# Cross attention scores from unmasked q: keys split into an even and an odd part, two row groups in turn, two slots a step

## The chip, the cores and the metric

The kernel is one launch of a whole two-layer decoder on one core of a Trainium2 chip. The metric is the device time of that launch in microseconds. A difference of about 0.2% (some 4.4 us) can be told from none.

## The reference, cut to what matters

`x` is 16 sequences of 128 tokens with 256 features, in float32. Six sublayers are each added to `x` after a layer norm; two of them are cross attentions against the context, the second with a causal and a padding mask:

```python
x = x + mamba(ln(x));  x = x + xattn_0(ln(x), ctx, ctx);         x = x + experts_0(ln(x))
x = x + self(ln(x));   x = x + xattn_1(ln(x), ctx, ctx, masks);  x = x + experts_1(ln(x))

def xattn(Q, K, V):                      # 16 heads of 16 features, 128 queries, 128 keys
    q, k, v = heads(Q @ Wq.T + bq), heads(K @ Wk.T + bk), heads(V @ Wv.T + bv)
    s = einsum('bhqd,bhkd->bhqk', q, k) / 4       # in xattn_1: NEG where padded, + causal mask
    return heads_back(softmax(s) @ v) @ Wo.T + bo
```

The diff touches the two cross attentions and one input constant that both of them load (`side`).

## The kernel before

Six stages run one after the other: `state_space`, `cross_attention` `x0` (unmasked), `mixture`, `self_attention`, `cross_attention` `x1` (masked), `routed_experts`. Every stage ends with its own block of all engines, so nothing of a later stage begins before the stage is over.

A cross attention works in **slots**. A slot is four heads of one sequence: 16 sequences of four slots, 64 slots in all. A **unit** is two sequences, eight slots; the queries, keys and values of one unit are projected together, one unit ahead, and kept twice (`q`, `k_t` and `v` have two buffers). Features stand on the partitions, so that a head owns 16 of the 128 partitions of one of two blocks `m`. Slot `r` of a sequence has heads `8*m + 2*r + o`, with `m` and `o` 0 or 1: they lie in the partitions 32r to 32r+31 of both blocks, the even head in the first 16 of them.

Every engine runs its own list of instructions, written out by step `c`: `step(k, c)` does stage after stage of the pipeline, each for the slot that is `lag` steps back (`at(k, c, lag)`), and `ends(c, lag)` is true once per sequence. The order in `step` is the order on the engine's queue. What a step does, with D for what VectorE does with the scores:

- TensorE (`pe`): scores of slot c into bank `ps_s[c % 2]` (L973); transposes of the probabilities of slot c-2 into the single bank `ps_t` (L983); probabilities times v for slot c-3 (L997: four heads in four groups of 32 columns of the array); and once per sequence `heads_t` back (BACK, L1008), the transposes of `mixed` (HEADS_TURN, L1016) and the output projection (PROJECT, L87 to L89 into `x_p`). Once per unit, at step 3, 5 and 6 of it: the transposes of the next unit's input (`turn`, L926), the projections of k and q (`project`) and that of v (`project_v`).
- VectorE (`dve`): D is, in `x0`, the row maxima (L1215) and the subtraction (L1217, `shift_ready`); in `x1` adding the mask (L1209, `scores_taken`) and the maxima (L1212), the subtraction being GpSimd's (L898). Around D: `layer_norm` (step 3) and `take_v` (step 7) ahead of it, SCALE (L1195, L1197) ahead of it, `mixed_lo` (L1222, at PROJECT) and the addition to `x` (L1229, L1231, at ADD) behind it, then `turned_low` (L1135, step 4), `take_k` (`x1`, step 5) and `odd_heads` (steps 6 and 7).
- ScalarE (`ac`): the copy of the heads out of `ps_o` (GATHER, L1082), the copy of `ps_t` of slot c-2 (L1089), the exponential of slot c (L1094), `mixed_hi` (L1100, at HEADS_TURN), then `turned_high` (step 3), `take` (step 5) and `even_heads` (steps 6 and 7).

Scores of a head need only its 16 partitions. The kernel before makes eight copies of q for each unit, each times one column of `side` that is 1 in the 16 partitions of one head and 0 elsewhere (four by ScalarE, four by VectorE), and multiplies each with all 128 partitions of k: four matmuls of 128 rows and 128 moving columns for a slot. A float32 matmul is two passes in the trace, so a slot's scores are 8 pieces. TensorE waits for the bank's last reader alone, that of slot c-2:

```python
pe.wait_ge(taken, n + 1)     # taken: scores_taken in x1, shift_ready in x0; both start at 2
```

Of the kernel before, what the change touches and what calls it, by code (L numbers as in the profile page):

```python
# [759 lines left out]
def cross_attention(core, w, name, masked):  # L760
# [17 lines left out]
    TURN, USE, GATHER, BACK, SCALE, HEADS_TURN, PROJECT, ADD = 2, 3, 7, 8, 9, 10, 11, 13  # L778
# [4 lines left out]
    with ExitStack() as ctx:  # L783
# [11 lines left out]
        side = sb("side", [P, SIDES])  # L795
        b_scaled = sb("b_scaled", [P, KT])
        context = sb("context", [P, UB, DM])
        if masked:
# [8 lines left out]
        q_all = sb("q_all", [P, KT, UT])  # L807

        q = [[sb(f"q{i}_{h}", [P, KT, UT]) for h in range(SIDES)] for i in range(2)]
        k_t = [sb(f"k{i}", [P, KT, UT]) for i in range(2)]  # L810
# [14 lines left out]
                 "cn_low k_ready k_taken v_ready v_taken xn_ready bias_added xn_turned xn_high xn_low q_ready q_scaled "  # L825
                 "q_even q_odd scores_ready scores_taken scores_masked shift_ready probs_ready probs_turned "
# [34 lines left out]
        with nc.Block() as block:  # L861
# [45 lines left out]
            def _(pe):  # L907
# [8 lines left out]
                def turn(t, first=False):  # L916
# [3 lines left out]
                    if not first:  # L920
                        pe.wait_ge(s["v_taken"], t)
                        pe.wait_ge(s["q_scaled"], t)
# [19 lines left out]
                def project_v(t):  # L942

                    pe.wait_ge(s["k_taken"], t + 1)
# [13 lines left out]
                def step(k, c):  # L958
                    n, t, _, there = at(k, c, 0)
                    if there:  # L960

                        r, cols = c % ROWS, slice(c // ROWS % UB * SEQ, (c // ROWS % UB + 1) * SEQ)
                        i = c // US % 2
                        pe.wait_ge(taken, n + 1)
                        if c % US == 0:
                            pe.wait_ge(s["k_taken"], t + 1)
                        if c % US < ROWS:
                            pe.wait_ge(s["q_even"], ROWS * t + r + 1)
                            pe.wait_ge(s["q_odd"], ROWS * t + r + 1)
# [67 lines left out]
            def _(ac):  # L1037
# [15 lines left out]
                def take(t, i):  # L1053
                    if not masked:
                        ac.wait_ge(s["k_ready"], t + 1)
                        for m in range(KT):
                            last = nc.scalar.activation(k_t[i][:, m, :], ps_f[0][:, m * UT:(m + 1) * UT], ACT.Identity,
                                                        bias=b_k[:, m:m + 1])
                        last.then_inc(s["k_taken"], 1)
                    ac.wait_ge(s["q_ready"], t + 1)  # L1060
                    for m in range(KT):
                        last = nc.scalar.activation(q_all[:, m, :], ps_f[1][:, m * UT:(m + 1) * UT], ACT.Identity,
                                                    bias=b_scaled[:, m:m + 1], scale=HD ** -0.5)
                    last.then_inc(s["q_scaled"], 1)

                def even_heads(t, i, pairs):
                    ac.wait_ge(s["q_scaled"], t + 1)
                    for r in pairs:
                        nc.scalar.activation(q[i][2 * r][:], q_all[:], ACT.Copy,
                                             scale=side[:, 2 * r:2 * r + 1]).then_inc(s["q_even"], 1)  # L1070

                def front(t):
                    turned_high(t)
                    take(t, 0)
                    even_heads(t, 0, range(ROWS))

                def step(k, c):
                    if ends(c, GATHER):
# [5 lines left out]
                    n, _, _, there = at(k, c, TURN)  # L1084
                    if there:
# [4 lines left out]
                                             ACT.Copy).then_inc(s["probs_copied"], 1)  # L1090
                    n, t, _, there = at(k, c, 0)
# [21 lines left out]
            def _(dve):  # L1113
# [25 lines left out]
                def take_k(t, i):  # L1139
                    dve.wait_ge(s["k_ready"], t + 1)  # L1140
                    kept = keep[:, bass.ds(t * UB, UB), :].rearrange("p b t -> p (b t)")
                    for m in range(KT):
                        last = nc.vector.scalar_tensor_tensor(out=k_t[i][:, m, :], in0=ps_f[0][:, m * UT:(m + 1) * UT],
# [1580 lines left out]
```

## Time and profile before

| | |
|---|---|
| median of 3 runs | 2202.63 us (2201.84 to 2204.2) |
| the profiled execution | 2204.21 us, its span 2202.4 us |
| TensorE busy | 1681.4 us (76%) |
| VectorE busy | 1565.6 us (71%) |
| ScalarE busy | 1269.2 us (58%) |
| GpSimd busy | 807.0 us (37%) |
| D of the 64 slots of `x0` begins | 649.3 to 835.5 us |
| D of the 64 slots of `x1` begins | 1551.9 to 1753.8 us |
| mean granted TensorE clock | 0.889 of full speed |

Times inside a trace count from the start of the span. Busy time is a mean over six stages with limits of their own, so it says little here; what counts is the order of waits inside the two cross attentions. "x_s" in the trace is `ps_s` of either attention, "x_t" is `ps_t`, "x_o" `ps_o`, "x_h" `ps_h`, "x_p" `ps_p`, "x_f" `ps_f`. A row of a timeline merges like instructions in a row (their count stands behind the x); the matmuls are pipelined, so one that follows starts before the row's duration is over. PEclk 1.00 is 2.4 GHz, and the other of the two levels is 1.2 GHz.

### The profile page before, as it was taken

How to read it: one execution, taken by the hardware profiler on the slowest of the kernel's cores; microseconds unless marked ns; L12 is line 12 of the kernel's file. 1: busy time of each engine (PE TensorE's matmuls, PEld its weight loads, DVE VectorE, ACT ScalarE, POOL GpSimd, SP SyncE). 2: the span in 40 equal slices, each digit the busy share in tenths (PEclk: the TensorE clock that was granted, in tenths of full speed). 3: DMA queues.
4: the chain of work that ended last, by engine and by line, in shares of the span. 5: the costliest groups of instructions: out<-in, count | busy, mean ns of one | idle time of the engine just before them, and what ended most of it. 6: DMA issues, size and time to landing. Idle time of an engine off the chain costs nothing. (4 is left out here: it accounts for less than half of the span.)

```text
span 2202.4 us, 34290 instructions
## 1 busy us (share of the span) xinstructions
PE 1681.4 (76%) x12397; PEld 1499.1 (68%) x12397; DVE 1565.6 (71%) x2410; ACT 1269.2 (58%) x2420; POOL 807.0 (37%) x427
## 2 busy tenths in 40 slices
PE   5465757655669996999999987996888835999980
PEld 2355545554568775989999976885777725999970
DVE  3998989989957775347767565664877764677656
ACT  4576766855636664447878633332555515888860
POOL 2988887798710000240000153443333343000005
PEclk8776878777789998999999998998999967999995
DMA  5001100000010002035666329001000016666623
GB/s 180 29 30 36 33 29 29 30 29 29 19 39 11 10 6 85 24 104 197 218 223 214 113 89 315 0 0 38 13 11 10 1 58 240 222 211 208 224 90 107
DMA packets 91810, 195.70 MB, mean 89 GB/s; under 512 B 16848, under 2 KB 66640, under 8 KB 80016
## 3 DMA queue, kind: packets, MB, share of 16 engines
q1 hardware_dynamic: 73952, 165.86, 22.6%
q0 software_dynamic: 6144, 16.79, 2.4%
q10 hardware_dynamic: 11568, 11.14, 1.5%
q8 instruction: 87, 1.43, 0.3%
q14 instruction: 59, 0.48, 0.1%
HBM read 150.37 MB, written 43.38 MB: 88 GB/s over the span
## 5 line engine op out<-in xcount | busy, mean ns | idle before, releaser
L87 PE MATMUL e_u<-e_xnt_lo,e_w_hi 128*128 128x256 f32 (+1 forms) x800 | 255.5, 319 | 32.8 <-DVE e_w_lo L2209 14.6
L384 PE MATMUL m_ps_t<-ident,m_h 128*128 128x128 f32 x512 | 102.2, 365 | 219.2 <-DVE m_h L686 189.1
L87 PE MATMUL e_a<-e_w_lo,e_hid_hi 128*128 128x256 f32 x928 | 262.6, 283 | 0.0
L88 PE MATMUL e_a<-e_w_hi,e_hid_lo 128*128 128x256 f32 x928 | 262.5, 283 | 0.0
L89 PE MATMUL e_a<-e_w_hi,e_hid_hi 128*128 128x256 f32 x928 | 262.4, 283 | 0.0
L88 PE MATMUL e_u<-e_xnt_hi,e_w_lo 128*128 128x256 f32 (+1 forms) x800 | 242.9, 304 | 0.0
L89 PE MATMUL e_u<-e_xnt_hi,e_w_hi 128*128 128x256 f32 (+1 forms) x800 | 242.1, 303 | 0.0
L384 PEld LDWEIGHTS m_ps_t<-ident,m_h 128*128 128x128 f32 x512 | 81.0, 188 | 232.7 <-DVE m_h L686 201.4
L671 DVE RECIPROCAL m_quot<-m_quot 128x512 f32<-128x512 f32 x64 | 212.8, 3331 | 27.6 <-POOL m_quot L266 27.3
L1759 DVE TENSOR_TENSOR e_hid_lo<-e_hid,e_hid_hi 128x256 fp32r<-128x256 f32 (+1 forms) x216 | 108.6, 503 | 173.1 <-ACT e_hid_hi L1575 170.9
L1568 ACT ACTIVATE e_hid<-e_u,e_b 128x256 f32<-128x256 f32 (+1 forms) x216 | 115.9, 536 | 138.8 <-PE e_u L89 136.6
L87 PEld LDWEIGHTS e_u<-e_xnt_lo,e_w_hi 128*128 128x128 f32 x800 | 154.4, 193 | 45.2 <-DVE e_w_lo L2209 19.0
L87 PEld LDWEIGHTS e_a<-e_w_lo,e_hid_hi 128*128 128x128 f32 x928 | 178.1, 192 | 3.1 <-DVE e_hid_lo L1759 0.2
L88 PEld LDWEIGHTS e_a<-e_w_hi,e_hid_lo 128*128 128x128 f32 x928 | 177.9, 192 | 2.5
L89 PEld LDWEIGHTS e_a<-e_w_hi,e_hid_hi 128*128 128x128 f32 x928 | 177.8, 192 | 0.0
L560 ACT ACTIVATE m_ps_e<-m_delta,m_half_rate 128x512 f32<-128x512 f32 x128 | 83.2, 683 | 149.5 <-DVE m_h L686 149.5
L395 PEld LDWEIGHTS m_ps_y<-ident,m_ht 128*128 128x128 f32 x1024 | 160.2, 244 | 8.4 <-issue 8.3
L395 PE MATMUL m_ps_y<-ident,m_ht 128*128 128x128 f32 x1024 | 162.0, 326 | 0.0
L89 PEld LDWEIGHTS e_u<-e_xnt_hi,e_w_hi 128*128 128x128 f32 x800 | 154.5, 193 | 5.8
L88 PEld LDWEIGHTS e_u<-e_xnt_hi,e_w_lo 128*128 128x128 f32 x800 | 155.1, 194 | 2.9
L686 DVE TENSOR_TENSOR_SCAN m_h<-m_decay,m_ps_e 128x1024 f32<-128x1024 f32 x64 | 146.3, 2286 | 2.2
L295 POOL TENSOR_TENSOR m_wb<-m_den,m_quot 128x2048 f32<-128x2048 f32 x32 | 144.9, 4529 | 2.5
(391 smaller groups left out, 4760.0 us busy)
## 6 DMA issues: line engine op xcount, KB each, us to landing
e_raw<-in_e_W SPq DMA_DIRECT2D x90, 1024.0 KB, 4.8
m_b_all<-m_rows SPq DMA_DIRECT2D x32, 512.0 KB, 3.7
regions<-zeros SPq DMA_DIRECT2D x1, 16384.0 KB, 53.5
sorted_out<-e_block_out ACTq DMA_DIRECT2D x42, 256.0 KB, 2.2
e_block_in<-regions SPq DMA_DIRECT2D x23, 256.0 KB, 3.2
e_b<-in_e_b SPq DMA_DIRECT2D x45, 128.0 KB, 5.0
sorted_in<-zeros SPq DMA_DIRECT2D x1, 4864.0 KB, 18.2
e_block_in<-sorted_in SPq DMA_DIRECT2D x19, 256.0 KB, 5.3
```

What stands on the lines that cost most here:

```text
L87: nc.tensor.matmul(out, lh, rl, start=first, stop=False, skip_group_check=skip)
L88: nc.tensor.matmul(out, ll, rh, start=False, stop=False, skip_group_check=skip)
L89: return nc.tensor.matmul(out, lh, rh, start=False, stop=last, skip_group_check=skip)
L295: nc.gpsimd.tensor_tensor(wb[:, at].rearrange("p k c t -> p k (c t)"), den[:, at].rearrange("p k c t -> p k (c t)"), quot[:, at].rearrange ...
L384: last = nc.tensor.transpose(ps_t[:, b // 2, left:left + P], h[:, at, k, c, b * P:(b + 1) * P], ident[:])
L395: last = nc.tensor.matmul(ps_y[:, c, b * P:(b + 1) * P], ht[:, j % 2, b, c * P:(c + 1) * P], ident[:], start=(n == 0 and b == 0), stop=(n ...
L560: last = nc.scalar.activation(ps_e[:, c, :], delta[:, g % 2, c, :], ACT.Tanh, scale=half_rate[:, c, n:n + 1])
L671: nc.vector.reciprocal(quot[:, at, c, :], quot[:, at, c, :]).then_inc(s["half_inverted"], 1)
L686: nc.vector.tensor_tensor_scan(h[:, at, k].rearrange("p c t -> p (c t)"), a, e, 0.0, ALU.mult, ALU.add).then_inc(s["state_ready"], 1)
L1568: nc.scalar.activation(hid[:, m % HID, cols], ps_u[m % UP][:, cols], ACT.Relu, bias=b_1[:, weight_set(n) % 4, f:f + 1]).then_inc(s["hid_re ...
L1759: nc.vector.tensor_tensor(hid_lo[:, m % RING, cols], hid[:, m % HID, cols], hid_hi[:, m % RING, cols].bitcast(F32), ALU.subtract).then_inc ...
```

## The change

q is no longer masked: one ScalarE pass per block writes q and its bias (`take_q`). The keys are written twice instead, as an even part (times a column of `side` that is 1/4 in the even heads' partitions) by ScalarE, `keys_even`, and an odd part by VectorE, `keys_odd`, side by side in `k_t`. The two parts of a block are one moving operand of 256 columns, and 32 partitions of q are the weights. TensorE does scores only in even steps, for slots c and c+1 at once, in turn between their two groups of 32 rows and their two banks; it waits for the readers of both banks. The lags of GATHER, BACK, SCALE, HEADS_TURN, PROJECT and ADD are one less, and ScalarE's copy of `ps_t` stands ahead of the copy of the heads.

```diff
-    TURN, USE, GATHER, BACK, SCALE, HEADS_TURN, PROJECT, ADD = 2, 3, 7, 8, 9, 10, 11, 13
+    TURN, USE, GATHER, BACK, SCALE, HEADS_TURN, PROJECT, ADD = 2, 3, 6, 7, 8, 9, 10, 12
...
-        q_all = sb("q_all", [P, KT, UT])
-        q = [[sb(f"q{i}_{h}", [P, KT, UT]) for h in range(SIDES)] for i in range(2)]
-        k_t = [sb(f"k{i}", [P, KT, UT]) for i in range(2)]
+        q = [sb(f"q{i}", [P, KT, UT]) for i in range(2)]
+        k_all = sb("k_all", [P, KT, UT]) if masked else None
+        k_t = [sb(f"k{i}", [P, KT * UB, 2, SEQ]) for i in range(2)]
...
                 def project_v(t):
-                    pe.wait_ge(s["k_taken"], t + 1)
+                    if masked:
+                        pe.wait_ge(s["k_taken"], t + 1)
+                    else:
+                        pe.wait_ge(s["k_even"], t + 1)
+                        pe.wait_ge(s["k_odd"], t + 1)
...
-                    if there:
-                        r, cols = c % ROWS, slice(c // ROWS % UB * SEQ, (c // ROWS % UB + 1) * SEQ)
+                    if there and c % 2 == 0:
+                        cols = slice(c // ROWS % UB * SEQ, (c // ROWS % UB + 1) * SEQ)
                         i = c // US % 2
-                        pe.wait_ge(taken, n + 1)
+                        pe.wait_ge(taken, n + 2)
...
                         for m in range(KT):
-                            for o in range(2):
-                                j = 2 * m + o
-                                last = nc.tensor.matmul(ps_s[c % 2][:, j * SEQ:(j + 1) * SEQ],
-                                                        q[i][2 * r + o][:, m, cols], k_t[i][:, m, cols],
-                                                        start=True, stop=True)
-                        last.then_inc(s["scores_ready"], 1)
+                            for bank in range(2):
+                                r = c % ROWS + bank
+                                pair = slice(2 * r * HD, 2 * (r + 1) * HD)
+                                keys = k_t[i][pair, m * UB + c // ROWS % UB, :, :].rearrange("p o t -> p (o t)")
+                                last = nc.tensor.matmul(ps_s[bank][:, m * 2 * SEQ:(m + 1) * 2 * SEQ], q[i][pair, m, cols],
+                                                        keys, start=True, stop=True)
+                                if m == KT - 1:
+                                    last.then_inc(s["scores_ready"], 1)
...
+                def keys_even(t, i):
+                    if masked:
+                        ac.wait_ge(s["k_taken"], t + 1)
+                        nc.scalar.activation(k_t[i][:, :, 0, :], k_all[:].rearrange("p k (b t) -> p (k b) t", t=SEQ),
+                                             ACT.Copy, scale=side[:, 0:1]).then_inc(s["k_even"], 1)
+                    else:
+                        ac.wait_ge(s["k_ready"], t + 1)
+                        for m in range(KT):
+                            last = nc.scalar.activation(k_t[i][:, m * UB:(m + 1) * UB, 0, :],
+                                                        ps_f[0][:, m * UT:(m + 1) * UT].rearrange("p (b t) -> p b t", t=SEQ),
+                                                        ACT.Identity, bias=b_even[:, m:m + 1], scale=side[:, 0:1])
+                        last.then_inc(s["k_even"], 1)
...
                     if ahead(c, 5):
-                        take(t + 1, (c // US + 1) % 2)
-                    for half in range(2):
-                        if ahead(c, 6 + half):
-                            even_heads(t + 1, (c // US + 1) % 2, (2 * half, 2 * half + 1))
+                        keys_even(t + 1, (c // US + 1) % 2)
+                        take_q(t + 1, (c // US + 1) % 2)
...
+                def keys_odd(t, i):
+                    if masked:
+                        dve.wait_ge(s["k_taken"], t + 1)
+                        nc.vector.tensor_scalar(k_t[i][:, :, 1, :], k_all[:].rearrange("p k (b t) -> p (k b) t", t=SEQ),
+                                                side[:, 1:2], None, ALU.mult).then_inc(s["k_odd"], 1)
+                    else:
+                        dve.wait_ge(s["k_even"], t + 1)
+                        for m in range(KT):
+                            last = nc.vector.tensor_scalar(
+                                k_t[i][:, m * UB:(m + 1) * UB, 1, :],
+                                ps_f[0][:, m * UT:(m + 1) * UT].rearrange("p (b t) -> p b t", t=SEQ),
+                                b_k[:, m:m + 1], side[:, 1:2], ALU.add, ALU.mult)
+                        last.then_inc(s["k_odd"], 1)
...
                     if masked and ahead(c, 5):
-                        take_k(t + 1, (c // US + 1) % 2)
-                    for half in range(2):
-                        if ahead(c, 6 + half):
-                            odd_heads(t + 1, (c // US + 1) % 2, (2 * half, 2 * half + 1))
+                        take_k(t + 1)
+                    if ahead(c, 5):
+                        keys_odd(t + 1, (c // US + 1) % 2)
```

## Rows read from the trace of the kernel before

**Rows 1.** Stretches of `x0`, `x1`, and a pause: length, busy (count) by engine, PEclk.

```profile
700.00:750.00 50.00, 45.64 (x454) 39.46 (x455) 36.50 (x76) 32.01 (x60) 2.54 (x2) 1.00 0.04 11
...
1600.00:1650.00 50.00, 44.77 (x430) 38.81 (x429) 38.96 (x75) 26.12 (x50) 18.61 (x17) 0.97 0.04 11
1634.00:1640.00 6.00, 5.08 (x38) 4.62 (x42) 1.45 (x4) 3.17 (x7) 2.28 (x2) 0.72 0.10 32
```

**Rows 2.** Timeline, TensorE, one unit of `x0`: start, duration, what ran, idle before.

```profile
741.91 0.39 PE L87 MATMUL x_p<-x_lo,x_mixed_hi 128*128 128x256 f32 x1 [0.74 <-DVE x_mixed_lo L1222]
...
742.73 1.05 PE L973 MATMUL x_s<-x_k,x_q 128*128 128x128 f32 x8
...
753.77 1.06 PE L973 MATMUL x_s<-x_k,x_q 128*128 128x128 f32 x8
754.67 0.60 PE L983 MATMUL x_t<-ident,x_shifted 128*128 128x128 f32 x4
755.20 0.43 PE L997 MATMUL x_o<-x_probs_t,x_v 128*32 128x128 f32 x8
755.55 0.66 PE L1008 MATMUL x_h<-ident,x_heads_t 128*128 128x128 f32 x4
...
757.82 0.39 PE L87 MATMUL x_f<-x_cnt_lo,x_hi 128*128 128x256 f32 x1
...
760.78 1.05 PE L973 MATMUL x_s<-x_k,x_q 128*128 128x128 f32 x8
...
762.75 0.36 PE L87 MATMUL x_f<-x_lo,x_cnt_hi 128*128 128x256 f32 x1
...
767.96 1.05 PE L973 MATMUL x_s<-x_k,x_q 128*128 128x128 f32 x8
```

**Rows 3.** Timeline, VectorE, the same unit.

```profile
741.45 0.41 DVE L1222 TENSOR_TENSOR x_mixed_lo<-x_p,x_mixed_hi 128x256 fp32r<-128x256 f32 x1
741.78 0.87 DVE L1151 TENSOR_SCALAR x_q<-x_q_all,x_side 128x512 f32<-128x512 f32 x2
...
747.42 0.41 DVE L1229 TENSOR_TENSOR x_stream<-x_stream,x_p 128x256 f32 x1
...
748.32 0.68 DVE L1215 TENSOR_REDUCE x_top<-x_s 128x4 f32<-128x512 f32 x1
...
754.87 0.69 DVE L1215 TENSOR_REDUCE x_top<-x_s 128x4 f32<-128x512 f32 x1 [2.84 <-PE x_s L973]
...
756.20 0.68 DVE L1135 TENSOR_TENSOR x_cnt_lo<-x_f,x_cnt_hi 128x512 fp32r<-128x512 f32 x1
...
757.39 0.24 DVE L1195 RECIPROCAL x_inv_sum<-x_h 128x16 f32<-128x16 f32 x1
...
764.46 0.76 DVE L1157 TENSOR_TENSOR x_v<-x_f,x_b_v 128x256 f32<-128x256 f32 x2 [0.38 <-PE x_f L89]
```

**Rows 4.** Timeline, ScalarE, the same unit.

```profile
755.30 0.60 ACT L1089 ACTIVATE x_probs_t<-x_t 128x512 f32<-128x512 f32 x1 [0.68 <-PE x_t L983]
756.31 0.63 ACT L1094 ACTIVATE x_shifted<-x_shifted 128x512 f32<-128x512 f32 x1 [0.41 <-DVE x_shifted L1217]
...
760.06 0.82 ACT L1057 ACTIVATE x_k<-x_f,x_b_k 128x256 f32<-128x256 f32 x2
```

**Rows 5.** Timeline, TensorE, units of `x1`.

```profile
1634.92 0.53 PE L997 MATMUL x_o<-x_probs_t,x_v 128*32 128x128 f32 x8 [1.86 <-ACT x_heads_t L1082]
...
1653.18 1.05 PE L973 MATMUL x_s<-x_k,x_q 128*128 128x128 f32 x8
...
1678.43 0.43 PE L997 MATMUL x_o<-x_probs_t,x_v 128*32 128x128 f32 x8 [1.52 <-ACT x_heads_t L1082]
...
1679.60 1.05 PE L973 MATMUL x_s<-x_k,x_q 128*128 128x128 f32 x8
```

**Rows 6.** Timeline, GpSimd and then ScalarE, in `x1`.

```profile
1644.44 1.04 POOL L898 TENSOR_TENSOR x_shifted<-x_masked_s,x_top 128x512 f32<-128x512 f32 x1 [2.16 <-DVE x_top L1212]
...
1645.52 0.63 ACT L1094 ACTIVATE x_shifted<-x_shifted 128x512 f32<-128x512 f32 x1 [2.08 <-POOL x_shifted L898]
```

More of the change, by code:

```diff
@@ L794, in cross_attention @@
         b_v, b_o = sb("b_v", [P, DM]), sb("b_o", [P, DM])
-        side = sb("side", [P, SIDES])
-        b_scaled = sb("b_scaled", [P, KT])
+        side = sb("side", [P, 2])
+        b_even = sb("b_even", [P, KT])
         context = sb("context", [P, UB, DM])
@@ L1051, in turned_high @@
                                              ACT.Copy).then_inc(s[high], 1)
-                def take(t, i):
-                    if not masked:
+                def keys_even(t, i):
[4 more added lines that the diff above has]
+                    else:
@@ L1060, in take, with take_q @@
+                        last.then_inc(s["k_even"], 1)
+                def take_q(t, i):
                     ac.wait_ge(s["q_ready"], t + 1)
                     for m in range(KT):
[L1062 to L1070, printed above, removed]
+                        last = nc.scalar.activation(q[i][:, m, :], ps_f[1][:, m * UT:(m + 1) * UT], ACT.Identity,
+                                                    bias=b_q[:, m:m + 1])
+                    last.then_inc(s["q_taken"], 1)
@@ L1072, in front @@
                 def front(t):
                     turned_high(t)
-                    take(t, 0)
-                    even_heads(t, 0, range(ROWS))
+                    keys_even(t, 0)
+                    take_q(t, 0)
                 def step(k, c):
+                    n, _, _, there = at(k, c, TURN)
+                    if there:
+                        ac.wait_ge(s["probs_turned"], ROWS + n + 1)
+                        ac.wait_ge(s["heads_ready"], n + 1)
+                        nc.scalar.activation(probs_t[:, c % 2, :], ps_t[:],
+                                             ACT.Copy).then_inc(s["probs_copied"], 1)
@@ L1083, in step @@
                                              ACT.Copy).then_inc(s["heads_copied"], 1)
-                    n, _, _, there = at(k, c, TURN)
-                    if there:
-                        ac.wait_ge(s["probs_turned"], ROWS + n + 1)
-                        ac.wait_ge(s["heads_ready"], n + 1)
-                        nc.scalar.activation(probs_t[:, c % 2, :], ps_t[:],
-                                             ACT.Copy).then_inc(s["probs_copied"], 1)
                     n, t, _, there = at(k, c, 0)
@@ L1137, in turned_low, with take_k @@
                                                 ALU.subtract).then_inc(s[done], 1)
-                def take_k(t, i):
+                def take_k(t, first=False):
                     dve.wait_ge(s["k_ready"], t + 1)
+                    if not first:
+                        dve.wait_ge(s["k_even"], t)
                     kept = keep[:, bass.ds(t * UB, UB), :].rearrange("p b t -> p (b t)")
                     for m in range(KT):
-                        last = nc.vector.scalar_tensor_tensor(out=k_t[i][:, m, :], in0=ps_f[0][:, m * UT:(m + 1) * UT],
+                        last = nc.vector.scalar_tensor_tensor(out=k_all[:, m, :], in0=ps_f[0][:, m * UT:(m + 1) * UT],
                                                               scalar=b_k[:, m:m + 1], in1=kept, op0=ALU.add,
@@ L1146, in take_k @@
                     last.then_inc(s["k_taken"], 1)
-                def odd_heads(t, i, pairs):
-                    dve.wait_ge(s["q_scaled"], t + 1)
-                    for r in pairs:
-                        nc.vector.tensor_scalar(q[i][2 * r + 1][:], q_all[:], side[:, 2 * r + 1:2 * r + 2], None,
-                                                ALU.mult).then_inc(s["q_odd"], 1)
+                def keys_odd(t, i):
[11 more added lines that the diff above has]
+                        last.then_inc(s["k_odd"], 1)
                 def take_v(t, i):
@@ L1167, in front @@
                     split_low(core, dve, [t[:] for t in raw], split, s["w_high"], s["w_low"])
-                    nc.vector.tensor_scalar(b_scaled[:], b_q[:], HD ** -0.5, None, ALU.mult).then_inc(s["side_set"], 1)
+                    nc.vector.tensor_scalar(b_even[:], b_k[:], side[:, 0:1], None, ALU.mult).then_inc(s["side_set"], 1)
                     turned_low(t)
@@ L1177, in front @@
                         dve.wait_ge(s["mask_ready"], 2)
-                        take_k(t, 0)
-                    odd_heads(t, 0, range(ROWS))
+                        take_k(t, True)
+                    keys_odd(t, 0)
                     dve.wait_ge(s["ones_set"], 1)
@@ L2659, in constants @@
 def constants():
-    at = {"side": np.kron(np.eye(P // 16), np.ones((16, 1))).astype(np.float32)}
+    at = {"side": np.kron(np.tile(np.eye(2), (4, 1)), np.full((16, 1), 16 ** -0.5)).astype(np.float32)}
     at["e1_upper"] = np.triu(np.ones((P, P), np.float32), 1)
```

16 lines of the change are left out of this document (6 added, 10 removed).

## The prediction, made before the changed kernel ran

> **What bounds the kernel now.** I read the page's slices first, to find the two attentions; then the busy times of stretches in each [rows 1]; then the timeline of each engine through one unit [rows 2 to 5]; last who waited for whom. In `x0` TensorE is busy 45.6 of 50 us while VectorE and ScalarE are busy 36.5 and 32.0 [rows 1]. One unit, from scores of its slot 0 to the same of the next, takes 767.96 - 742.73 = 25.2 us [rows 2]. What TensorE issues in it, from start to start in [rows 2]: scores of a slot (S) 754.67 - 753.77 = 0.90; its four transposes (T) 0.53; probabilities times v (PV) 0.35; the heads back (XH) 0.5, taken like T; PROJECT 742.73 - 741.91 = 0.82; HEADS_TURN two pieces of 0.11; `turn` eight such, 0.9; `project` 760.78 - 757.82 = 2.96; `project_v`, half as many pieces, 1.5. The sum is 8 x 1.78 + 2 x (0.5 + 0.82 + 0.22) + 0.9 + 2.96 + 1.5 = 22.7 us, so TensorE waits only 2.5 us a unit, 0.74 of it ahead of PROJECT for VectorE's `mixed_lo` [rows 2]. `x0` is TensorE's.
>
> In `x1` a unit takes 1679.60 - 1653.18 = 26.4 us [rows 5] for the same 22.7 of work. Of the 3.7 us of waits, two are PV's for ScalarE: 1.86 at step 3 and 1.52 at step 7 [rows 5]. The row names the copy of the heads. On ScalarE's queue the copy of `ps_t` of slot c-2 stands behind that one, and both stand behind the exponential of slot c-1, which waits for GpSimd (1.04 us, then ScalarE had been idle for 2.08) [rows 6]. After one of these pauses the granted clock fell: 0.72 over 6 us is 3.4 us at 1.2 GHz [rows 1, 5], which halves the speed of TensorE and so costs it 1.7 us. There are three such stretches in `x1`, of which one stands in the rows, and none in `x0` between its first scores and its last.
>
> **The change, part by part.** *The masks.* Four passes of VectorE (two took 0.87 us [rows 3]) and four of ScalarE go in each unit. Neither engine is the limit; what they delay are steps 6 and 7. Nothing is booked for it beyond what the walk below gives.
>
> *The scores.* A slot's 8 pieces of 128 columns take 0.11 each. A pair of slots now has four matmuls of two passes and 256 columns: 8 passes of 2 x 0.11 = 0.22. If the two row groups do not overlap, that is 1.78 us, what two slots took before, and nothing is won. If they do, it is 4 x 0.22 = 0.89. No row shows row groups side by side. The nearest are the column groups of PV: 8 pieces of as many columns as those of S are over in 0.35 instead of 0.90 [rows 2], so groups of the array do run side by side here. I take 0.89 and keep 1.78 for the range. A change of shape costs something: T ahead of PV takes 0.53 and not 4 x 0.11, so I add 0.09: 0.98 a pair. TensorE's sum falls to 22.7 - 7.2 + 3.9 = 19.4 us a unit.
>
> *The handover.* This is what the change pays. Before, S of slot c waited for D of slot c-2, and ran under D of slot c-1. Now it waits for both readers, and VectorE has no scores until the pair is done. Last piece to D is 754.87 - 754.67 = 0.20 [rows 2, 3], so D of the first slot begins 1.15 us (0.98 + 0.20, rounded down) after the pair does. Only work of VectorE after the second D or ahead of the next first one covers this; that between the two D does not, and queued behind the waiting S stand T and PV of older slots, which ScalarE waits for.
>
> So I walk through one unit of `x0`, pair by pair, from S to the next S. D lasts 1.33 to the next instruction and 1.44 to where ScalarE starts [rows 3, 4].
> - Slots 0, 1: D, ADD (748.32 - 747.42 = 0.90 [rows 3]), D: 1.15 + 1.33 + 0.90 + 1.44 = 4.8. TensorE has 3.5 us to do and stands still for 1.3.
> - Slots 2, 3: PROJECT is now at step 2, and waits for `mixed_lo`, behind D of slot 2: 1.15 + 1.33 + 0.46 (741.45 to 741.91 [rows 2, 3]) = 2.9, while TensorE was done with S, T and PV at 1.9. Then 0.82 + 0.53 + 0.35 + 0.5 + 0.9 for PROJECT, T, PV, XH, `turn`: 6.0.
> - Slots 4, 5: `project` waits for the first `turned_low`: 1.15 + 1.33 + 0.90 + 0.68 = 4.1 [rows 3], and lasts 2.96: 7.0.
> - Slots 6, 7: D of slot 5 is over at 1.15 + 1.33 + 0.90 + 1.19 (both `turned_low`, 756.20 to 757.39) + 1.44 = 6.0 of the pair before. On ScalarE the exponential, `mixed_hi` and `keys_even` (like the two rows of 0.82 [rows 4]) end at 7.7; `keys_odd`, two passes like `take_v`'s 0.76 [rows 3], ends at 8.5, which makes D of slot 6 late by 0.3. Then `mixed_lo` at 3.2, PROJECT to 4.1, v ready 764.46 - 762.75 = 1.70 later at 5.8, `take_v` to 6.6, D of slot 7: 8.0.
>
> Sum 25.8 against 25.2: `x0` gets slower, +0.6 for each of six full units, +4. The first unit has little other work to hide the handover (+1.5), the last has neither `take_v` nor `project` (+0.5), and its tail is one step shorter (-1). `x0`: +5.
>
> `x1` differs in three things. The bank is free after the first instruction of D, so the turnaround is 0.7 shorter; the pauses of 1.86 and 1.52 go, since the copy of `ps_t` stands ahead of the copy of the heads, and GATHER meets no PROJECT in its step; and `keys_odd` reads SBUF, in time. Pairs: 1.15 + 1.33 + 0.90 + 0.72 + 0.2 (SCALE, not quite covered) = 4.3; 6.2 (0.2 more than in `x0`, `mixed_hi` being behind an exponential that waits for GpSimd); 7.0; 1.15 + 1.33 + 0.46 + 0.82 + 1.70 + 0.8 + 0.72 = 7.0. Sum 24.5 against 26.4: -1.9 for six units, -11.5. The three stretches at the lower clock go with the pauses, -4.5. First and last unit and tail: -3. `x1`: -19.
>
> Net -14 us. The profiled execution took 2204.2 and lies 1.6 above the median; 2204.2 - 14 = 2190.2, and I forecast 2190 for the median.
>
> A rule of the Trainium skill bears on the scores (TensorE: Matmul & The Clock Gate, Part 3, "Packing small matmuls"): matmuls in distinct groups of 32 rows run concurrently, four of 512 columns measured 3.07 times as fast. Two groups at its ratio of 0.77 a group would be an estimate of 1.78 / 1.54 = 1.16 us for a pair instead of 0.98, which adds at most 0.2 in 64 pairs, 12 us, and gives 2202, between the forecast and the first rival below; no run here shows it yet. Against the change stands another (TensorEngine Tiling, "Key Properties"): changing the tiling mode drains the array. This case's trace agrees for columns, with 0.53 against 0.44.
>
> **Rivals.**
> - *The row groups take turns* (the other side). Bank 0 is complete after the sixth pass, 1.33 instead of 0.89: 0.44 later in 64 pairs, +28: 2218. TensorE's own sum is not what decides then. It turns from gain to loss where bank 0 is ready 14 / 64 = 0.22 us later than I take it, at 1.1 us. For it: every full-height piece in the rows runs alone. Against it: PV.
> - *The clock falls in `x0`.* The pause of 1.3 us in the first pair lies among T and PV of 0.35 to 0.53 [rows 2]; a pause of 1.86 ended in half speed in `x1`, three times, while the equal pauses of other units did not [rows 5]. Once in each of eight units at 1.5 is +12: 2202.
> - *TensorE keeps the pace.* If the waits stayed at 2.5 and 3.7 us a unit and the saved 3.3 came off whole, both attentions would lose 8 x 3.3 and `x1` its slow clock: -57, 2147. For it: TensorE's 91% in `x0`. Against it: the wait for two readers. Anything below 2175 counts here.
> - *Nothing moves*: the gains and losses of the two attentions cancel within 4 us.
>
> **How the numbers follow.** Forecast 0.46, with its own range 2178 to 2199; turns 0.22; clock 0.14; pace 0.12; nothing 0.06. Faster by over 0.2% (below 2198.2): 0.44 + 0.12 + 0.03 + 0.01 = 0.60. Within: 0.02 + 0.08 + 0.05 = 0.15. Slower: 0.22 + 0.03 = 0.25. The range reaches up to the turns, 2219, and down to 2166, part of the pace.
>
> **What would show it.** Right: in `x0` VectorE waits for scores about 1.1 us in pairs 0 to 3, PROJECT waits about 1 us at steps 2 and 6, a unit of 25.8; in `x1` no wait of 1.5 us or more at PV, a unit of 24.5, PEclk 1.00 throughout; S of a pair over in about 1 us. Wrong: S of a pair over in 1.8 us; PEclk below 1 in `x0`; a unit of `x0` near 22, with VectorE's waits covered.

## The result, and the profile after

The changed kernel takes 2217.53 us (median of four runs, 2213.59 to 2218.94) against 2203.09 for the kernel before beside it: ratio 1.0061, 95% interval 1.0044 to 1.0077. It is slower by 0.6%; 2190 was forecast, and the time lies just inside the range. The profiled execution is the fastest of the four: 2213.59 us with a span of 2211.8, against 2202.4 before, so 9.4 us are to be found in it.

Where D of the 64 slots begins tells which attention they are in. The rows of these starts are many, so the table has the differences: from D of slot 0 of a unit to the same of the next (us), and the whole stretch from the first D to the last.

| | units 0 to 6 | first D to last |
|---|---|---|
| `x0` before | 19.05, 24.97, 25.24, 25.23, 25.22, 25.22, 25.13 | 186.2 |
| `x0` after | 27.55, 26.76, 27.47, 30.56, 27.47, 27.33, 27.22 | 212.1 |
| `x1` before | 21.84, 26.28, 26.41, 27.93, 26.41, 27.96, 26.46 | 201.8 |
| `x1` after | 23.61, 24.57, 24.86, 24.72, 24.71, 24.48, 24.37 | 186.8 |

`x0` lost 25.9 us where 5 were booked, `x1` won 15.0 where 19 were; everything outside these two stretches is 1.5 shorter. First the stretches of the changed kernel, in the columns of [rows 1]: the first unit of `x0`, its middle, a place inside it, and the middle of `x1`.

```profile
650.00:667.00 17.00, 15.82 (x82) 11.28 (x83) 7.34 (x13) 7.34 (x13) 1.27 (x1) 0.50 0.05 16
700.00:750.00 50.00, 41.25 (x346) 30.13 (x346) 31.59 (x65) 24.60 (x47) 2.55 (x2) 0.90 0.04 11
752.00:756.00 4.00, 3.44 (x16) 3.45 (x17) 0.50 (x2) 0.69 (x2) 0.00 (x0) 0.57 0.00 0
1600.00:1650.00 50.00, 42.51 (x397) 30.88 (x397) 37.07 (x74) 26.17 (x51) 19.09 (x18) 1.00 0.04 12
```

The last number but two is PEclk. In the first unit it is 0.50, which is 1.2 GHz throughout; in the middle of `x0` it is 0.90 where [rows 1] had 1.00; in `x1` it is 1.00 where they had 0.97. The granted clock was at 1.2 GHz in nine stretches of `x0`: 17.1 us from 650.1 on, 6.8 us from 735.4 on, and seven of 3.4 us, from 680.8, 708.1, 752.5, 766.1, 793.4, 820.7 and 848.0 on. The kernel before had none there. In `x1` there is one, of 10.2 us in the first unit, where before had three of 3.4.

TensorE's timeline in the first unit of `x0`, after:

```profile
650.21 2.08 PE L978 MATMUL x_s<-x_k,x_q 32*128 32x256 f32 x8 [2.83 <-DVE x_shifted L1231]
652.22 1.11 PE L988 MATMUL x_t<-ident,x_shifted 128*128 128x128 f32 x4
654.11 1.09 PE L988 MATMUL x_t<-ident,x_shifted 128*128 128x128 f32 x4 [0.78 <-ACT x_probs_t L1089]
...
657.61 2.08 PE L978 MATMUL x_s<-x_k,x_q 32*128 32x256 f32 x8
```

The second pair's scores had to wait 2.83 us for VectorE's readers (the handover, with nothing else to do yet), and from there on everything takes twice as long: S of a pair 652.22 - 650.21 = 2.01 us, T 1.11 on the row instead of 0.66. The kernel before has no wait over 0.71 us in its first unit.

TensorE's timeline through one unit of `x0`, after, to be read against [rows 2]:

```profile
720.06 1.13 PE L978 MATMUL x_s<-x_k,x_q 32*128 32x256 f32 x8
721.12 0.66 PE L988 MATMUL x_t<-ident,x_shifted 128*128 128x128 f32 x4
721.71 0.43 PE L1002 MATMUL x_o<-x_probs_t,x_v 128*32 128x128 f32 x8
723.47 0.39 PE L87 MATMUL x_p<-x_lo,x_mixed_hi 128*128 128x256 f32 x1 [1.33 <-DVE x_mixed_lo L1236]
...
728.04 1.13 PE L978 MATMUL x_s<-x_k,x_q 32*128 32x256 f32 x8 [0.79 <-DVE x_shifted L1231]
...
730.45 0.66 PE L988 MATMUL x_t<-ident,x_shifted 128*128 128x128 f32 x4 [0.33 <-ACT x_probs_t L1089]
...
733.04 1.13 PE L978 MATMUL x_s<-x_k,x_q 32*128 32x256 f32 x8 [1.22 <-DVE x_shifted L1231]
...
736.01 0.58 PE L87 MATMUL x_p<-x_lo,x_mixed_hi 128*128 128x256 f32 x1 [0.89 <-DVE x_mixed_lo L1236]
...
737.45 1.06 PE L988 MATMUL x_t<-ident,x_shifted 128*128 128x128 f32 x4
...
739.93 1.06 PE L926 MATMUL x_f<-ident,x_context 128*128 128x128 f32 x4
740.79 1.06 PE L926 MATMUL x_f<-ident,x_xn 128*128 128x128 f32 x4
741.78 1.33 PE L978 MATMUL x_s<-x_k,x_q 32*128 32x256 f32 x8
```

Read from above: a pair's 8 passes take 721.12 - 720.06 = 1.06 us, as forecast within 0.1; TensorE waits at PROJECT (1.33, 0.89) and for the readers of both banks (0.79, 1.22), as the walk had it; and behind the pause of 1.22, within that of 0.89, the clock falls (at 735.4), so that T takes 1.06 instead of 0.66 on the row. That is in the middle of the unit's work. From the first pair of slots 0 and 1 to the next (728.04 to 733.04) it is 5.0 us, where the walk had 4.8.

VectorE's timeline at the start of the same unit, after:

```profile
720.76 0.99 DVE L1162 TENSOR_SCALAR x_k<-x_f,x_b_k,x_side 128x256 f32<-128x256 f32 x2 [1.88 <-ACT x_k L1066]
721.67 0.68 DVE L1229 TENSOR_REDUCE x_top<-x_s 128x4 f32<-128x512 f32 x1
722.39 0.69 DVE L1231 TENSOR_TENSOR x_shifted<-x_s,x_top 128x512 f32<-128x512 f32 x1
723.00 0.41 DVE L1236 TENSOR_TENSOR x_mixed_lo<-x_p,x_mixed_hi 128x256 fp32r<-128x256 f32 x1
```

`keys_odd` delays D of slot 6, and PROJECT's `mixed_lo` stands behind that D. TensorE was done at 722.1 and gets it at 723.4.

TensorE's timeline in `x1`, after, against [rows 5]:

```profile
1624.91 1.13 PE L978 MATMUL x_s<-x_k,x_q 32*128 32x256 f32 x8
...
1627.90 0.66 PE L988 MATMUL x_t<-ident,x_shifted 128*128 128x128 f32 x4 [0.91 <-ACT x_probs_t L1089]
...
1632.52 0.39 PE L87 MATMUL x_p<-x_lo,x_mixed_hi 128*128 128x256 f32 x1 [1.16 <-DVE x_mixed_lo L1236]
...
1645.90 0.39 PE L87 MATMUL x_p<-x_lo,x_mixed_hi 128*128 128x256 f32 x1 [0.89 <-DVE x_mixed_lo L1236]
```

After the first unit, which has a wait of 2.10 us for the readers, no pause of 1.5 us is left, none lies at PV, and the clock holds.

### The profile page after: what moved, and what is told of

It is laid out like the page before. It is cut to its first block and busy times, and to the rows that moved or that the text cites. A ratio compares the mean times of both kernels' runs of the same rounds, so it can differ in the third digit from the quotient of the medians.

```text
span 2211.8 us, 33073 instructions
## 1 busy us (share of the span) xinstructions
PE 1665.2 (75%) x11885; PEld 1437.2 (65%) x11885; DVE 1541.3 (70%) x2370; ACT 1234.8 (56%) x2364; POOL 805.8 (36%) x427
## 3 DMA queue, kind: packets, MB, share of 16 engines
q8 instruction: 84, 1.38, 0.3%
## 5 line engine op out<-in xcount | busy, mean ns | idle before, releaser
L88 PEld LDWEIGHTS e_a<-e_w_hi,e_hid_lo 128*128 128x128 f32 x928 | 178.4, 192 | 2.5
```

The costliest lines, as they stand in the source:

```text
L88: nc.tensor.matmul(out, ll, rh, start=False, stop=False, skip_group_check=skip)
```

## The experiments

All ratios are to runs of the kernel before on the same chip, with 95% intervals. "Units" are as in the table above; "falls" are stretches at 1.2 GHz between the first D and the last. Units and falls are those of one profiled execution of each kernel, and differ from one execution to the next; the times and ratios are of all its runs.

### The changed kernel again

Expected: 

> The changed kernel itself, beside the others of this set on one chip. Every theory: x0 units of 26 to 28, the clock falling in most of them, a first unit of 27 to 28; ratio to the kernel before between 1.003 and 1.008.

Measured: 2215.93 us, ratio 1.0046 (1.0033 to 1.0058). `x0`: 25.78, 25.25, 26.12, 27.77, 27.49, 27.32, 27.21 (204.7 in all; falls at 649.6 for 13.7 us, and 3.4 us each in units 3 to 7). The code is the same and the units are not: without a fall a unit takes 25.25 to 26.12 (the walk's 25.8), with one 27.2 to 27.8. The second and third unit had a fall in the profiled execution before and none here: 26.76 against 25.25 and 27.47 against 26.12. So a fall of 3.4 us costs 1.4 to 1.5, a little under half its length, and its place is not fixed by the code. This profiled execution (2209.24 us) is the fastest of its ten. Its third unit, at full clock, from S to S of its four pairs:

```profile
697.44 1.13 PE L978 MATMUL x_s<-x_k,x_q 32*128 32x256 f32 x8 [0.79 <-DVE x_shifted L1231]
...
702.28 1.13 PE L978 MATMUL x_s<-x_k,x_q 32*128 32x256 f32 x8 [1.05 <-DVE x_shifted L1231]
...
708.41 1.13 PE L978 MATMUL x_s<-x_k,x_q 32*128 32x256 f32 x8
...
715.58 1.13 PE L978 MATMUL x_s<-x_k,x_q 32*128 32x256 f32 x8
...
723.55 1.13 PE L978 MATMUL x_s<-x_k,x_q 32*128 32x256 f32 x8 [0.79 <-DVE x_shifted L1231]
```

The pairs last 4.84, 6.13, 7.17 and 7.97 us, where the walk had 4.8, 6.0, 7.0 and 8.0.

### The clock kept up with unused work

```diff
+                    if not masked and c % US == 1 and c < SLOTS:
+                        for _ in range(12 if c == 1 else 4):
+                            nc.tensor.matmul(ps_h[:, 0:P], ident[:], ident[:], start=True, stop=True)
                     unit = at(k, c, 0)[1] + 1
```

The results of the added matmuls are not used. Expected: 

> The changed kernel with added matmuls in x0 alone, whose results are not used: 4 full-height float32 matmuls of 128 columns into the unused bank of the heads behind HEADS_TURN at step 1 of each unit (8 pieces, 0.9 us, in a pause of 1.2 us), and 12 at step 1 of the first unit. Theory 'the clock': the changed kernel lost 26 us in x0 because the granted clock falls in pauses; filling them keeps it at 2.4 GHz, the unit goes from 27.4 to about 25.9 and the first unit from 27.6 to about 21: x0 -15 us, about 2202 in all. Rival 'the handover alone': the low clock costs nothing since VectorE sets the pace; the time stays at 2217 or rises by the pieces.

```profile
650.00:667.00 17.00, 15.70 (x143) 12.34 (x142) 11.56 (x21) 10.25 (x19) 1.27 (x1) 1.00 0.05 16
700.00:750.00 50.00, 41.98 (x374) 31.25 (x374) 32.14 (x66) 25.60 (x49) 2.54 (x2) 0.97 0.03 11
```

Measured: 2202.29 us, ratio 0.9976 (0.9964 to 0.9989), against 1.0046 and 1.0061 without: 15 to 19 us less, although TensorE has more to do. The rows are the same two stretches as above: PEclk 1.00 instead of 0.50, and 0.97 instead of 0.90. The first unit takes 20.87 instead of 27.55; the others 25.96 to 26.27, and 27.63 and 27.42 where a fall was left. `x0` in all: 196.7, where the first profile had 212.1 and the kernel before 186.2. So the clock made up most of what `x0` lost, 15.4 of 25.9 us with two falls left; the rest is the handover, and the unused work itself.

### The same unused work in the kernel before

```diff
+                    if not masked and c % US == 2 and c < SLOTS:
+                        for _ in range(12 if c == 2 else 4):
+                            nc.tensor.matmul(ps_h[:, 0:P], ident[:], ident[:], start=True, stop=True)
```

Expected: 

> The kernel before with extra matmuls in x0 whose results nothing reads: 4 in every unit and 12 in the first, the same number as in the kernel with fill. It is the control for that one: here the clock does not fall in x0, so nothing can be won by keeping it up. Theory (the fill helps only by the clock): a unit of x0 is 0 to 0.5 us longer, ratio 1.000 to 1.002. Rival (the fill helps in some other way, such as shifting the order of waits): x0 shorter by 5 us or more, ratio 0.998 or less.

Measured: 2212.42 us, ratio 1.0025 (1.0013 to 1.0037). The first unit of `x0` is 21.48, 2.4 longer than before, and the six others are 25.88, some 0.65 longer, a little more than the theory allowed; `x1` had four falls instead of three. Where no clock is to be saved, such work only costs. The rival is out.

### One slot a step, in the changed kernel

```diff
-                    if there and c % 2 == 0:
+                    if there:
-                        pe.wait_ge(taken, n + 2)
+                        pe.wait_ge(taken, n + 1)
-                            for bank in range(2):
+                            for bank in (c % 2,):
```

This keeps the split keys and gives up the pair: one row group at a time, and TensorE waits for one bank. Expected: 

> The changed kernel with the scores of one slot a step and the old wait for one bank; 256 columns and 32 rows stay, so no two row groups side by side. 4 passes of 0.22 are 0.89 a slot, as before the change, plus 0.2 for two changes of shape. Theory 'the handover costs x0': with S under D again the x0 unit is 24.5 to 25.5 and the clock stays up, x0 -15 us or more against the changed kernel, x1 within 5 of it: 2195 to 2205. Rival 'TensorE's time counts': its sum rises by about 3.9 + 0.8 a unit, x0 and x1 both slower than the changed kernel, 2225 or more.

```profile
764.97 1.12 PE L978 MATMUL x_s<-x_k,x_q 32*128 32x256 f32 x4
766.03 0.66 PE L988 MATMUL x_t<-ident,x_shifted 128*128 128x128 f32 x4
```

Measured: 2258.85 us, ratio 1.0229 (1.0206 to 1.0252), units of `x0` 27.1 to 30.3, of `x1` 26.8 to 30.2. Four passes take 766.03 - 764.97 = 1.06 us, what eight take in a pair: two row groups cost nothing more than one. The rival was right: even a unit of `x0` without a fall takes 27.1, against 25.25 to 26.12 with pairs, so whatever is saved by waiting for one bank is less than the doubled time of the scores costs. And the clock did not stay up: five falls in `x0` (17.1 us at the start, 27.3 at the end) and five in `x1`, though TensorE waits only about 2 us in a unit.

### The lags and the order of copies alone, in the kernel before

```diff
-    TURN, USE, GATHER, BACK, SCALE, HEADS_TURN, PROJECT, ADD = 2, 3, 7, 8, 9, 10, 11, 13
+    TURN, USE, GATHER, BACK, SCALE, HEADS_TURN, PROJECT, ADD = 2, 3, 6, 7, 8, 9, 10, 12
```

and ScalarE's copy of `ps_t` ahead of the copy of the heads. Expected: 

> The kernel before with only the lags of GATHER to ADD one less and ScalarE's copy of ps_t ahead of the copy of the heads; masks of q and one slot a step stay. Theory 'x1 won by its order, not by pairs': the pauses of 1.9 and 1.5 us at PV go, the x1 unit is 24.0 or less and no clock falls in x1: x1 -15 us or more, x0 within -4 to +2: 2182 to 2190. Rival 'x1 won by the pairs': x1's unit stays over 25.5, less than 5 us won.

```profile
1632.81 0.63 PE L983 MATMUL x_t<-ident,x_shifted 128*128 128x128 f32 x4 [1.10 <-ACT x_probs_t L1083]
...
1637.36 0.39 PE L87 MATMUL x_p<-x_lo,x_mixed_hi 128*128 128x256 f32 x1 [1.37 <-DVE x_mixed_lo L1222]
...
1651.33 0.39 PE L87 MATMUL x_p<-x_lo,x_mixed_hi 128*128 128x256 f32 x1 [1.04 <-DVE x_mixed_lo L1222]
```

Measured: 2205.3 us, ratio 0.9987 (0.9976 to 0.9999). After the first unit, `x0` units 25.1 to 25.3, `x1` 26.6 to 27.1, stretch 201.8 as before: without a single fall, but each unit longer. The pauses at PV are gone, and have moved to T (1.10) and PROJECT (1.37, 1.04). So `x1` of the changed kernel wins by its pairs, and not by this order. Beside the changed kernel, which has the same order and the pairs, this is also the measure of the pairs: 0.9987 without, 1.0046 to 1.0061 with them.

This kernel and the one just above have the same lags and one slot a step, and what TensorE does differs in the shape of the scores alone: 128 rows and 128 columns here, 32 rows and 256 columns there. (ScalarE and VectorE make masked queries here and split keys there.) Their stretches, in the columns of [rows 1], first here and then there:

```profile
700.00:750.00 50.00, 45.59 (x452) 39.06 (x451) 36.76 (x76) 31.38 (x60) 1.91 (x3) 1.00 0.03 11
...
1600.00:1650.00 50.00, 43.90 (x432) 37.01 (x433) 38.97 (x76) 26.48 (x51) 18.42 (x17) 1.00 0.04 12
```

```profile
700.00:750.00 50.00, 46.93 (x344) 32.74 (x343) 32.43 (x66) 23.47 (x43) 2.54 (x2) 0.93 0.04 12
...
1600.00:1650.00 50.00, 48.22 (x336) 34.19 (x336) 31.28 (x59) 22.04 (x41) 14.75 (x15) 0.88 0.03 12
```

TensorE waits no less here, the first unit of `x0` apart (0.71 us against 1.50 there): 1.16 and 1.05 us in a unit of `x0` against 1.28 and 0.90, and in `x1` 1.10, 1.38 and 1.04 against 1.02 and 0.89. Yet here PEclk is 1.00 with no fall in either attention, and there it is 0.93 and 0.88 with ten. The runs that were not profiled agree: the mean clock of every run is 0.885 to 0.889 here and 0.868 to 0.871 there. So pauses of about 1 us do not bring the clock down by themselves; that the scores use 32 rows bears on it.

### The old lags, in the changed kernel

```diff
-    TURN, USE, GATHER, BACK, SCALE, HEADS_TURN, PROJECT, ADD = 2, 3, 6, 7, 8, 9, 10, 12
+    TURN, USE, GATHER, BACK, SCALE, HEADS_TURN, PROJECT, ADD = 2, 3, 7, 8, 9, 10, 11, 13
```

Expected: 

> The changed kernel with the old lags 7, 8, 9, 10, 11, 13 and the rest of the change. Theory 'the lags matter little once slots are scored in pairs': PROJECT waits longer at step 3 but project_v no longer stands behind it, units of x0 and x1 within 1 us of the changed kernel's, total within 8 us. Rival 'the lags are what x1 won by': x1's unit goes from 24.6 to 26 or more, +10 us.

```profile
763.52 0.43 PE L1002 MATMUL x_o<-x_probs_t,x_v 128*32 128x128 f32 x8 [1.25 <-ACT x_heads_t L1095]
764.33 0.39 PE L87 MATMUL x_p<-x_lo,x_mixed_hi 128*128 128x256 f32 x1 [0.38 <-DVE x_mixed_lo L1236]
...
776.79 0.42 PE L1002 MATMUL x_o<-x_probs_t,x_v 128*32 128x128 f32 x8 [1.48 <-ACT x_heads_t L1095]
```

Measured: 2272.11 us, ratio 1.03 (1.0268 to 1.0331): the theory missed, and the rival had the direction with +10 us where 56 were measured (2272.11 against 2215.93). The copy of the heads now falls in an odd step, in which TensorE has no scores to issue, and PV waits for it. The clock fell eight times in `x0` and eleven in `x1`, up to 17.1 us long; `x0` took 217.1 and `x1` 228.6. With pairs the lags matter far more than without.

### `mixed` ahead, in the changed kernel

On ScalarE `mixed_hi` is moved in front of the exponential, on VectorE `mixed_lo` in front of D; the exponential and D stay as they are.

```diff
+                    if ends(c, HEADS_TURN):
+                        b = at(k, c, HEADS_TURN)[2]
+                        ac.wait_ge(s["mixed_turned"], 1 + b + 1)
+                        ac.wait_ge(s["out_ready"], b + 1)
+                        nc.scalar.activation(mixed_t[0][:], ps_p[:, 0:DM].rearrange("p (k t) -> p k t", k=KT),
+                                             ACT.Copy).then_inc(s["mixed_high"], 1)
                     n, t, _, there = at(k, c, 0)
                     if there:
                         ac.wait_ge(s["shift_ready"], 2 + n + 1)
...
+                    if ends(c, PROJECT):
+                        dve.wait_ge(s["mixed_high"], at(k, c, PROJECT)[2] + 1)
+                        nc.vector.tensor_tensor(mixed_t[1][:], ps_p[:, 0:DM].rearrange("p (k t) -> p k t", k=KT),
+                                                mixed_t[0][:].bitcast(F32), ALU.subtract).then_inc(s["mixed_low"], 1)
                     if there:
                         r = c % ROWS
```

Expected: 

> The changed kernel with two moves of order: ScalarE makes mixed_hi ahead of the exponential of its step, and VectorE makes mixed_lo ahead of D, in the gap in which it waits for the pair. Theory 'PROJECT waits behind D': the two waits of about 1 us at PROJECT go, in both attentions: x0 unit 27.4 to 25.4 or, if the clock stays up with it, 23.9; x1 unit 24.6 to about 22.8: -30 to -40 us, 2178 to 2187. Rival 'D's own chain is the limit' (S, D, D back to back): under -8 us.

```profile
722.93 1.13 PE L978 MATMUL x_s<-x_k,x_q 32*128 32x256 f32 x8 [0.79 <-DVE x_shifted L1235]
...
727.93 1.13 PE L978 MATMUL x_s<-x_k,x_q 32*128 32x256 f32 x8 [1.22 <-DVE x_shifted L1235]
```

Measured: 2187.11 us, ratio 0.9897 (0.9871 to 0.9924). `x0` units 27.46 (with a fall of 17.1 us), 22.89, then 23.64 to 23.91, and 26.57 in the seventh (a fall of 6.8), with two more falls in the eighth; `x1` 22.99 to 24.52 and one of 27.14 (a fall of 10.2). TensorE no longer waits for `mixed_lo`; the waits of 0.79 and 1.22 for the readers of both banks are the same as in the changed kernel.

### `mixed` ahead, and the clock kept up

The edit above and the unused matmuls (in `x1` only 8, in the first unit). Expected: 

> The order with mixed_hi and mixed_lo moved up, with added matmuls in the pauses: at step 1 of each unit of x0 (4) and at step 1 of the first unit of both attentions (12 and 8). Theory 'the clock is what is left to lose': the first unit of x0 goes from 27.5 to 20 to 21, of x1 from 23.6 to 22, and the single falls in later units of x0 go: 8 to 14 us less than without the added matmuls, ratio to before about 0.984. Rival 'the fall only hides behind other waits': under 3 us.

Measured: 2176.49 us, ratio 0.9861 (0.9834 to 0.9888). `x0` 20.87, then 23.53 to 23.94, with no fall before 826; `x1` 22.49 to 25.59, with four falls that the added work did not prevent.

### `turned_low` ahead as well

On VectorE, in `x0` alone, on top of the kernel just above:

```diff
+                    if not masked and ahead(c, 4):
+                        turned_low(t + 1)
                     if ends(c, PROJECT):
...
-                    if ahead(c, 4):
+                    if masked and ahead(c, 4):
                         turned_low(t + 1)
```

Expected: 

> The kernel with mixed_hi and mixed_lo moved up and the added matmuls, and in x0 turned_low moved ahead of D at step 4. Theory 'work between the two D of a pair is on the path, work in the gap is not': 0.5 to 1.0 us off each of seven units of x0, -3 to -7 us against the version without this move. Rival 'project sets this pair': TensorE's own 2.96 us of project keep it as it is, under 2 us.

Measured: 2171.37 us, ratio 0.984 (0.9814 to 0.9866). `x0` 20.87, then 23.19 to 23.52, no fall; `x1` 22.55, 27.18, 25.59 and then 23.0 to 23.1. `x0` is 176.3 in all against 178.4 without the move, 0.2 to 0.4 less in a unit where 0.5 to 1.0 was expected, and the two ratios' intervals overlap: what this move is worth is not shown beyond these 2 us of one execution.

### `mixed` ahead, in the kernel before

The same two moves in the kernel before, whose lags stay. Expected: 

> The kernel before with its own lags; only mixed_hi ahead of the exponential and mixed_lo ahead of D. Theory: in x0 the wait of 0.74 us ahead of PROJECT goes, twice a unit, unit 24.2 to 24.9; in x1 the pauses of 1.9 and 1.5 us ahead of PV stay, since the copy of the heads still waits behind the exponential, so a unit stays at 26 to 26.4; together minus 4 to minus 9 us, ratio 0.996 to 0.998. Rival (the waits only move): ratio 0.999 to 1.001.

```profile
1637.14 0.42 PE L997 MATMUL x_o<-x_probs_t,x_v 128*32 128x128 f32 x8 [1.25 <-ACT x_heads_t L1082]
...
1647.63 0.43 PE L997 MATMUL x_o<-x_probs_t,x_v 128*32 128x128 f32 x8 [1.50 <-ACT x_heads_t L1082]
```

Measured: 2182.33 us, ratio 0.989 (0.987 to 0.9909), 24 us where the theory gave 4 to 9. After the first unit, `x0` units 23.17 to 23.45, not 24.2; `x1` 25.64 to 25.81, its pauses at PV still there, but no fall.

### `mixed` ahead, single slots, the new lags

The kernel with lags and order of copies alone, and `mixed` ahead: the changed kernel's schedule, bettered, without its pairs. Expected: 

> Single-slot scores with eight masked copies of q as before, the shorter lags and the copy of ps_t first (as in the run with the lags only), and now also mixed_hi ahead of the exponential and mixed_lo ahead of D. This is the sibling of the kernel with pairs and the same order, without the pairs. Theory (pairs are needed: TensorE's own 22.7 us a unit plus what cannot be hidden sets the time, the order can take away only waits for mixed_lo): the waits at PROJECT of 1.37 and 1.04 us go, a unit of x0 is 24.0 to 24.8 instead of 25.2, a unit of x1 25 to 26, ratio to before 0.993 to 0.998. Rival (the order alone brings what pairs and order brought together): a unit of x0 of 23.8, of x1 of 23.0 to 24.5, ratio 0.990 or less.

Its two stretches, in the columns of [rows 1]:

```profile
700.00:750.00 50.00, 50.00 (x498) 42.80 (x497) 40.51 (x83) 34.21 (x65) 2.54 (x2) 1.00 0.05 16
1600.00:1650.00 50.00, 47.47 (x467) 40.74 (x466) 43.00 (x81) 30.40 (x59) 19.98 (x18) 1.00 0.03 11
```

Measured: 2171.9 us, ratio 0.9843 (0.9823 to 0.9862). The rival was right. TensorE is busy 50.00 of 50 us in `x0`, with no wait at all, and a unit after the first is 22.87 to 23.00: near the sum of 22.7 that the prediction made of its instructions. `x1` is at 24.52 to 24.53. Neither has a fall. Its sibling with pairs had 0.9897, and needed unused matmuls and one more move to come to 0.984.

### Single slots in `x0`, pairs in `x1`

The kernel just above for `x0`, the one with pairs and `mixed` ahead for `x1`, no unused work. Expected: 

> x0 with single-slot scores and eight masked copies of q, x1 with pairs; both with the shorter lags, the copy of ps_t first, mixed_hi ahead of the exponential and mixed_lo ahead of D; nothing added that goes unused. Theory (in x0 TensorE without waits sets a unit of 23.0 us and pairs only add the handover; in x1 the pairs' unit of 23.0 to 24.5 us beats the 24.5 of single slots): x0 as in the single-slot sibling, 22.9 to 23.0 a unit; x1 at 23.0 to 23.6, where not more than three units lose 1.5 us or more to the clock; ratio 0.980 to 0.984, and no slower than the better sibling. Rival (x1 with pairs loses to the clock what its units win): x1 as long as with single slots or longer, ratio 0.984 to 0.987.

```profile
700.00:750.00 50.00, 50.00 (x499) 42.98 (x499) 40.63 (x84) 34.15 (x64) 2.56 (x2) 1.00 0.05 15
...
1600.00:1650.00 50.00, 45.52 (x402) 33.01 (x399) 39.29 (x78) 27.48 (x53) 19.76 (x19) 0.93 0.03 11
```

Measured: 2168.65 us, ratio 0.9817 (0.9799 to 0.9835). `x0` is as expected (22.86 to 22.98, 172.1 in all). `x1` has 23.64, 23.00, 27.12, 25.61, 23.02, 23.08, 26.97, with four falls (PEclk 0.93 in the row), and takes 186.7, against 184.9 with single slots: in the profiled execution, which is the slowest of its five (2162.04 to 2172.43), the rival held for `x1`. The ratio lies in the theory's range but its interval overlaps that of the kernel above, whose span (2170.3 against 2170.6) is the same. Which of the two is faster stays open; both beat the kernel before and the changed one.

## Why the prediction was wrong

The forecast was -14 us and +14 was measured. Step by step:

- **The scores: right.** A pair was to take 0.98; it takes 1.06, and 4 passes alone take as long. The rival in which the row groups take turns (1.78 us) would have given 2218, almost the measured time, by a mechanism that did not occur. The Trainium skill (TensorE: Matmul & The Clock Gate, Part 3, "Packing small matmuls") has matmuls in distinct row groups run concurrently; the trace agrees, with 8 passes of two groups in the 1.06 us of 4 passes of one, and 1.06 is below the estimate of 1.16 made from its ratio.
- **The handover: right, at full clock.** 4.84, 6.13, 7.17 and 7.97 against 4.8, 6.0, 7.0 and 8.0 for the four pairs; 25.25 to 26.12 against 25.8 for a unit of `x0` without a fall; 20.87 against 19.05 in the first unit, 1.8 for the 1.5 booked (some of it is the unused work of that run).
- **The clock in `x0`: this is the step that failed.** The forecast took over "none in `x0` between its first scores and its last" from the kernel before. As a rival it had a chance of 0.14 and "once in each of eight units at 1.5 is +12". In the profiled execution it came in all eight units, mostly one fall of 3.4 us at 1.4 to 1.5 each, so number and size of those were near; what the rival left out is the first unit, where it stayed at 1.2 GHz for 17.1 us and cost 27.55 - 20.87 = 6.7, and the fourth, with falls of 6.8 and 3.4 us. By the unused work, which took 15.4 us out of `x0` with two falls left, at 1.5 each, the clock cost about 18 us of the 25.9 of this execution; the other 7 or so, with the unused work in them, are near the +5 booked. The wait of 2.83 us in the first unit stood in the forecast only as part of a +1.5. The later ones were in the walk: 1.3 us in the first pair, 1.0 at PROJECT. But such pauses alone do not explain the falls: the kernel with lags and order of copies alone has waits of 1.16 and 1.05 us in each unit of `x0` and no fall. What the forecast took over from the kernel before was a clock seen with scores on all 128 rows, and the change puts them on 32; the one-slot run, with that and no more waiting, fell as well. The rival spoke of the pauses and not of the rows.
- **`x1`: right in kind, 4 us too much.** 24.37 to 24.86 a unit against the walk's 24.5. In the six units the gain was 13.7 where 11.5 + 4.5 was booked (only two of the three falls lay in them), and the first unit got a fall and became 1.8 us longer, which leaves 1.3 of the 3 booked for first and last unit and tail. The reason given for the lost pauses, the order of the copies, is only half of it: alone it moves them to T and PROJECT and wins nothing in `x1`.
- **"`x0` is TensorE's": half right.** TensorE waited 2.5 us a unit, and I took these as given. Two moved instructions take most of them away (from 25.2 to 23.17 to 23.45, and with the new lags all of them, 22.97). A single wait of 0.74 stood for them in the rows; what follows behind it was not walked through. The pair frees 3.3 us of TensorE and puts waits for two readers in their place: 22.89 to 23.9 in a unit without a fall and without unused work, against the 22.97 of single slots without waits.
- **"TensorE keeps the pace"** did not happen in any run: with pairs the shortest full unit of `x0` was 22.89, where 25.2 - 3.3 = 21.9 was meant.

## What to carry to other kernels

Before shrinking the work of an engine that is 90% busy, find what its remaining waits stand behind: moving two short instructions ahead of long ones on ScalarE's and VectorE's queues brought 1.1% (1.6% with lags one shorter), and the change with all its new arithmetic lost 0.6%. Work saved on TensorE at the price of a wait can cost more than the wait, because the granted clock may fall behind it: give the clock a term of its own where a change adds pauses or takes rows off the matmuls, and another for the first unit, where no older work covers the pause. A walk through the waits gives the time at full clock only, so put the low stretches of the neighbouring stage on it.

## What was not expected of the hardware

- Two groups of 32 rows ran wholly side by side: 8 passes of 256 columns in 1.06 us, 4 passes of one group in 1.06 us. 4 x 0.22 = 0.89 of it is columns; the other 0.17, where 0.09 was taken, may be the changes of shape, which no run separates.
- In the first unit of `x0` the clock stayed at 1.2 GHz for 17.1 us while TensorE was busy 15.82 of 17.00 us (the lower clock itself stretches that); with 12 unused matmuls ahead, busy 15.70, it stayed at 2.4 GHz.
- Falls came behind pauses of 1.22 and 0.89 us, in most units of `x0` with pairs, in others not, and the same code had nine in one profiled execution and six in another. None of the six kernels with single slots on all 128 rows (the kernel before among them, and the last one's `x0`) had one in `x0`.
- It is not the pauses alone: one slot a step with 32 rows had ten falls in the two attentions, and with 128 rows, the same lags and waits no shorter in all, none. Nor is it the rows alone: with `mixed` and `turned_low` ahead and the unused work (on all 128 rows), the pairs had no fall in `x0`, and the kernel before had three in `x1`. How the two add up is open.
